# Expert weights read through registers, and the expert stage written out

### Which function is being tuned?

```python
def reference(x, ...):                          # x: 8 sequences of 2048 token ids, below 1250
    h = pe[x]                                   # (8, 2048, 128), f32
    h = h + mlstm(layernorm(h), ...)            # gated linear attention: 8 heads of 32, chunks
    h = h + moe(layernorm(h), Wr, br, W1, b1, W2, b2)
    return h

def moe(x, Wr, br, W1, b1, W2, b2):             # 8 experts, D = 128, hidden size H = 256
    xf = x.reshape(n, d)                        # n = 16384 tokens
    logits = xf @ Wr.T + br
    probs = jax.nn.softmax(logits, axis=-1)
    top2_prob, top2_idx = jax.lax.top_k(probs, 2)
    comb = jnp.zeros((n, e), x.dtype).at[jnp.arange(n)[:, None], top2_idx].add(top2_prob)
    h = jax.nn.gelu(jnp.einsum('nd,edh->enh', xf, W1) + b1[:, None, :], approximate=False)
    o = jnp.einsum('enh,ehd->end', h, W2) + b2[:, None, :]
    return jnp.einsum('ne,end->nd', comb, o)
```

### What was edited?

TensorE reads w2 for L874, and VectorE reads b2, straight from `w2_all` at a register's address, and the copy of w2 is gone. The copy of w1 moves to VectorE, two tiles ahead, into one of four buffers (with two copies before). Registers are loaded four tiles at a time: the expert numbers on TensorE and VectorE, the row addresses on SyncE. The turned rows have four input buffers instead of two. The loops over tiles and over gathers are written out, so that all their waits are on constants. In the part beside the gathers the combine of a step stands ahead of the next four tiles instead of behind them, counted from the index copy that precedes both.

```diff
-    CP = CUTS[1] - CUTS[0]
-    BESIDE = T0[1] // 2 + 4
+    AHEAD = 4
+    BESIDE = T0[1] + 8
...
-        tile_rows = [sb(f"tile_rows{g}", [P, RPT, D]) for g in range(2)]
-        w1_now = [sb(f"w1_now{g}", [P, FH + FK]) for g in range(2)]
-        w2_now = [sb(f"w2_now{g}", [P, FK + 1, D]) for g in range(2)]
+        tile_rows = [sb(f"tile_rows{i}", [P, RPT, D]) for i in range(AHEAD)]
+        w1_now = [sb(f"w1_now{i}", [P, FH + FK]) for i in range(AHEAD)]
...
+        PEELED = 24
+
+        def tile(n):
+            return Step(n // 2, n % 2)
+
+        def experts(engine, first, n):
+
+            _, values = nc.values_load_multi_w_load_instructions(expert_of[0:1, first:first + n], engines=[engine], min_val=0, max_val=NE - 1)
+            return dict(zip(range(first, first + n), values))
...
-            def load_tile(t):
-                row = sp.value_load(row_of[0:1, bass.ds(t.n, 1)], min_val=0, max_val=SLOT_ROWS - TR)
-                kept = [(tile_T, t.before.n + 1)] if t.before.exists else []
-                wait_apart(sp, (schedule_ready, 1), *kept)
-                sp.dma_start(tile_rows[t.g][:, :, :], slot_in[bass.ds(row, TR), :].rearrange("(p r) d -> p r d", r=RPT)).then_inc(tile_rows_in[t.g], 16)
+            def load_tiles(first, between=None):
+
+                _, rows = nc.values_load_multi_w_load_instructions(row_of[0:1, first:first + AHEAD], engines=[mybir.EngineType.SP], min_val=0, max_val=SLOT_ROWS - TR)
+                for i, row in enumerate(rows):
+                    if first:
+                        wait(sp, tile_T, 1, tile(first + i - AHEAD), 1)
+                    sp.dma_start(tile_rows[i][:, :, :], slot_in[bass.ds(row, TR), :].rearrange("(p r) d -> p r d", r=RPT)).then_inc(tile_rows_in[i], 16)
+                    if between is not None:
+                        between(i)
...
+            def beside(n):
+                def between(i):
+                    if i == 0:
+                        load_h1(Step(n // 2, n % 2))
+                    if i == 2 and n >= 2:
+                        store_out(Step(n // 2 - 1, n % 2))
+                return between
+
+            for n in range(NSTEP):
+                if BESIDE + AHEAD * n < NT:
+                    load_tiles(BESIDE + AHEAD * n, beside(n))
+                else:
+                    load_h1(Step(n // 2, n % 2))
+                    store_out(Step(n // 2 - 1, n % 2))
...
             def turn_tile(t):
-                wait_dma(pe_, tile_rows_in, t)
+                pe_.wait_ge(tile_rows_in[t.n % AHEAD], 16 * (t.n // AHEAD + 1))
                 wait(pe_, tile_T_kept, 1, t.before, 1)
                 for r in range(RPT):
-                    last = T.transpose(bank[0][:, t.g * TR + r * P:t.g * TR + (r + 1) * P], tile_rows[t.g][:, r, :], ident[:, :])
+                    last = T.transpose(bank[0][:, t.g * TR + r * P:t.g * TR + (r + 1) * P], tile_rows[t.n % AHEAD][:, r, :], ident[:, :])
                 last.then_inc(tile_T, 1)
...
-                    T.matmul(bank[1 + t.g + 2 * k][:, 0:TR], w1_now[t.g][:, k * P:(k + 1) * P], tile_xT[t.g][:, :], start=True, stop=True).then_inc(hidden_out, 1)
-
-            def contract(t):
+                    T.matmul(bank[1 + t.g + 2 * k][:, 0:TR], w1_now[t.n % AHEAD][:, k * P:(k + 1) * P], tile_xT[t.g][:, :], start=True, stop=True).then_inc(hidden_out, 1)
+
+            def contract(t, e):
                 wait(pe_, gelu_done, FK, t, FK)
-                wait(pe_, w2_picked, 1, t, 1)
                 wait(pe_, expert_biased, 1, t.before, 1)
                 for r in range(RPT):
                     for k in range(FK):
                         last = T.matmul(bank[6 + t.g][:, r * P:(r + 1) * P], hidden[t.g][:, k, r * P:(r + 1) * P],
-                                        w2_now[t.g][:, k, :], start=k == 0, stop=k == FK - 1)
+                                        w2_all[:, bass.ds(e, 1), k * D:(k + 1) * D].rearrange("p o n -> p (o n)"), start=k == 0, stop=k == FK - 1)
                 last.then_inc(expert_out, 1)
...
+            for i in range(NT):
                 if i == 1:
                     wait(pe_, h1_summed, 1, LAST, 1)
-                mlp(Step(i // 2, i % 2))
+                if i == T0[2]:
+                    pe_.wait_ge(schedule_ready, 3)
+                expand(tile(i))
+                if i % AHEAD == 0:
+                    e = {i - 1: e[i - 1]} if i else {}
+                    e.update(experts(mybir.EngineType.PE, i, AHEAD))
+                if i + 1 < NT:
+                    turn_tile(tile(i + 1))
+                if i:
+                    contract(tile(i - 1), e[i - 1])
...
+            def pick_w1(t, e):
+                wait(dve, gelu_done, FK, t.before.before, FK)
+                V.tensor_copy(w1_now[t.n % AHEAD][:, :], w1_all[:, bass.ds(e, 1), :].rearrange("p o n -> p (o n)")).then_inc(w1_picked, 1)
+
+            def bias_expert(t, e):
                 wait(dve, expert_out, 1, t, 1)
                 wait_dma(dve, tile_stored, t.before)
                 V.tensor_tensor(tile_out[t.g][:, :, :], bank[6 + t.g][:, 0:TR].rearrange("p (r d) -> p r d", r=RPT),
-                                w2_now[t.g][:, FK:FK + 1, :].broadcast_to([P, RPT, D]), ALU.add).then_inc(expert_biased, 1)
-
-            def mlp(t):
-                if not is_last_tile(t):
-                    keep_tile(t.next)
-                if t.prev.exists:
-                    bias_expert(t.prev)
+                                w2_all[:, bass.ds(e, 1), FK * D:(FK + 1) * D].broadcast_to([P, RPT, D]), ALU.add).then_inc(expert_biased, 1)
...
+            e = experts(mybir.EngineType.DVE, 0, AHEAD)
+            pick_w1(tile(0), e[0])
+            pick_w1(tile(1), e[1])
+            keep_tile(tile(0))
+            for i in range(NT):
+                if i % AHEAD == 0 and i + AHEAD < NT:
+                    e = {n: e[n] for n in range(max(i - 1, 0), i + AHEAD)}
+                    if i + AHEAD == T0[2]:
+                        dve.wait_ge(schedule_ready, 3)
+                    e.update(experts(mybir.EngineType.DVE, i + AHEAD, AHEAD))
+                beside = (i - BESIDE) // AHEAD if i >= BESIDE and i % AHEAD == 0 else -1
+                if beside >= 0:
+                    cut_slots(tile(beside))
+                if beside >= 1:
+                    combine(tile(beside - 1))
+                if i + 1 < NT:
+                    keep_tile(tile(i + 1))
+                if i + 2 < NT:
+                    pick_w1(tile(i + 2), e[i + 2])
+                if i:
+                    bias_expert(tile(i - 1), e[i - 1])
...
+                if PEELED <= i < PEELED + 4 * NB:
+                    move_slots(*divmod(i - PEELED, 4))
+                if i == PEELED + 4 * NB:
+                    dve.wait_ge(slots_at, NB)
+            bias_expert(tile(NT - 1), e[NT - 1])
+            for n in range((NT - BESIDE) // AHEAD, NSTEP):
+                cut_slots(tile(n))
+                combine(tile(n - 1))
             combine(LAST)
...
             def bend(t):
-                wait(act, w1_picked, 1, t, 1)
                 for k in range(FK):
                     wait(act, hidden_out, FK, t, k + 1)
                     if k == 0:
                         wait(act, expert_out, 1, t.before, 1)
                     A.activation(hidden[t.g][:, k, :], bank[1 + t.g + 2 * k][:, 0:TR], ACT.Gelu,
-                                 bias=w1_now[t.g][:, FH + k:FH + k + 1]).then_inc(gelu_done, 1)
+                                 bias=w1_now[t.n % AHEAD][:, FH + k:FH + k + 1]).then_inc(gelu_done, 1)
 
             def store_tile(t):
                 wait(act, expert_biased, 1, t, 1)
                 act.dma_start(slot_out[bass.ds(t.n * TR, TR), :].rearrange("(p r) d -> p r d", r=RPT), tile_out[t.g][:, :, :]).then_inc(tile_stored[t.g], 16)
 
-            def expert_number(t):
-                return act.value_load(expert_of[0:1, bass.ds(t.n, 1)], min_val=0, max_val=NE - 1)
-
-            def pick_w1(t, e):
-
-                used = [(hidden_out, FK * t.before.n + FK), (gelu_done, FK * t.before.n + FK)] if t.before.exists else []
-                wait_apart(act, (schedule_ready, 1), *used)
-                A.activation(w1_now[t.g][:, :], w1_all[:, bass.ds(e, 1), :].rearrange("p o n -> p (o n)"), ACT.Copy).then_inc(w1_picked, 1)
-
-            def pick_w2(t, e):
-                used = [(expert_biased, t.before.n + 1)] if t.before.exists else []
-                wait_apart(act, (schedule_ready, 1), *used)
-                A.activation(w2_now[t.g][:, :, :].rearrange("p k n -> p (k n)"), w2_all[:, bass.ds(e, 1), :].rearrange("p o n -> p (o n)"), ACT.Copy).then_inc(w2_picked, 1)
-
-            def mlp(t):
-                if not is_last_tile(t):
-                    e = expert_number(t.next)
-                    pick_w1(t.next, e)
-                bend(t)
-                if t.prev.exists:
-                    store_tile(t.prev)
-                if not is_last_tile(t):
-                    pick_w2(t.next, e)
-
```

(79 more changed lines are left out.)

### What did one profiled run look like?

One profiled execution on the slowest core, in us unless ns is written; L12 is line 12 of the kernel. 1 busy time (PEld: TensorE's weight loads), 2 busy tenths in 40 slices (PEclk: granted clock), 3 DMA queues, 4 the chain that ended last, 5 costly groups with the idle time before them and its releaser, 6 DMA issues. The chain is left out here.

```text
span 1927.3 us, 37542 instructions
## 1 busy us (share of the span) xinstructions
PE 1522.3 (79%) x10581; PEld 1241.6 (64%) x10581; DVE 1330.5 (69%) x4260; ACT 926.7 (48%) x2352; POOL 943.5 (49%) x947
## 2 busy tenths in 40 slices
PE   2599989989899898889889888888887778787500
PEld 1377777767677676667767776666776666666400
DVE  4278888888788888888888888787654334444422
ACT  1354555455554555444455544444265555555300
POOL 1323455465554655444555545554330036667676
PEclk8689999999999989989999999999898999999855
DMA  3423233322333234323223332323143346666543
GB/s 92 163 81 121 85 104 111 133 91 96 109 103 132 93 100 122 104 89 121 101 97 111 102 132 92 114 101 101 60 132 96 95 132 180 186 178 185 163 105 88
DMA packets 150870, 221.57 MB, mean 115 GB/s; under 512 B 23455, under 2 KB 127941, under 8 KB 146629
## 3 DMA queue, kind: packets, MB, share of 16 engines
q1 hardware_dynamic: 97925, 123.80, 18.9%
q0 software_dynamic: 30912, 76.07, 14.4%
q10 hardware_dynamic: 21888, 19.93, 3.0%
HBM read 159.24 MB, written 60.48 MB: 114 GB/s over the span
## 5 line engine op out<-in xcount | busy, mean ns | idle before, releaser
L1733 POOL DMA_INDIRECT expert_rows<-slot_out,slot_idx x256 | 244.2, 954 | 234.0 <-DVE slot_idx L1341 152.6
L1684 POOL TENSOR_SCALAR_AFFINE_SELECT decay<-decay 128x2048 f32<-128x2048 f32 x64 | 127.7, 2014 | 462.8 <-DMA decay<-stab_dram 462.8
L1696 POOL DMA_INDIRECT slot_in<-xn,slot_i x256 | 270.0, 1055 | 128.0 <-issue 74.0
L1506 ACT ACTIVATE decay<-decay,cols 128x128 f32<-128x128 f32 x1024 | 311.2, 387 | 17.4 <-POOL decay L1684 17.4
L737 PE MATMUL bank<-v,decay 128*128 128x132 f32 x2048 | 289.2, 289 | 16.6 <-DVE decay L1021 16.6
L737 PEld LDWEIGHTS bank<-v,decay 128*128 128x128 f32 x2048 | 262.6, 200 | 22.4 <-DVE decay L1021 20.2
L866 PE MATMUL bank<-tile_xT,w_now 128*128 128x256 f32 x608 | 171.9, 406 | 67.8 <-ACT w_now L1594 45.5
L1021 DVE TENSOR_TENSOR decay<-bank,decay 128x512 f32<-128x512 f32 x256 | 164.7, 685 | 41.9 <-ACT decay L1506 22.5
L1307 DVE COPY tile_xT<-bank 128x256 f32<-128x256 f32 x152 | 64.4, 424 | 166.8 <-PE bank L857 165.8
L866 PEld LDWEIGHTS bank<-tile_xT,w_now 128*128 128x128 f32 x608 | 105.1, 193 | 95.8 <-issue 65.1
L874 PE MATMUL bank<-w_now,hidden 128*128 128x128 f32 x1216 | 165.7, 280 | 0.6 <-ACT hidden L1580 0.6
(11 more groups left out here) (182 smaller groups left out, 2842.2 us busy)
## 6 DMA issues: line engine op xcount, KB each, us to landing
decay<-stab_dram SPq DMA_DIRECT2D x32, 2048.0 KB, 7.1
tile_rows<-slot_in SPq DMA_DIRECT2D x152, 128.0 KB
slot_out<-tile_out ACTq DMA_DIRECT2D x152, 128.0 KB
h<-h_sb SPq DMA_DIRECT2D x32, 256.0 KB, 3.0
h_again<-h SPq DMA_DIRECT2D x32, 256.0 KB
out<-out_rows SPq DMA_DIRECT2D x32, 256.0 KB, 3.3
slot_in<-xn,slot_i POOLq DMA_INDIRECT x256, 2.2
expert_rows<-slot_out,slot_idx POOLq DMA_INDIRECT x256
```

The lines of the kernel that those rows point to most:

```text
L1506: last = A.activation(e, e, ACT.Exp, bias=cols[st.g][:, 0, b * NH + h:b * NH + h + 1])
L1696: Q.indirect_dma_start(out=slot_in[:, :], out_offset=bass.IndirectOffsetOnAxis(ap=slot_i[st.g][:, j:j + 1], axis=0), in_=xn[st.g][:, j % G ...
L1733: Q.indirect_dma_start(out=expert_rows[st.g][:, j, :], out_offset=None, in_=slot_out[0:rows, :], in_offset=bass.IndirectOffsetOnAxis(ap=sl ...
```

### How fast was the old version?

| | |
|---|---|
| time, median of 3 runs | 1932.07 us (1924.81 to 1933.66) |
| profiled execution: its time, its span | 1929.09 us, 1927.3 us |
| busy: TensorE, VectorE, ScalarE, GpSimd | 79%, 69%, 48%, 49% of the span |
| mean granted TensorE clock | 0.924 |
| 1500 to 1600 us: TensorE, ScalarE busy, DMA share | 79.05 us, 58.76 us, 0.39 |
| 1600 to 1700 us: the same | 80.40 us, 57.22 us, 0.65 |
| 1850 to 1927 us: TensorE, GpSimd busy, DMA share | 0.00 us, 52.42 us, 0.36 |

### What was expected?

The prediction took TensorE to pace the expert tiles, and gathers, combine and following work to pace the cycle beside them. Savings on tiles (18 and 4), cycles (5) and tail (9) gave 1932 - 18 - 4 - 5 - 9 = 1896 us, range 1875 to 1922.

### What happened to the run time?

Slower: a run takes 0.88% more time than it did.

The change made the kernel slower: 1946.02 us (median of 6 runs, 1941.95 to 1951.13) against 1929.0 us for the kernel before (6 runs, 1924.81 to 1933.66). The ratio is 1.0088, with a 95% interval of 1.0065 to 1.0111. The profiled execution has a span of 1940.0 us against 1927.3, so it shows 12.7 us of the loss of 17.

The account below looks back on a forecast made before the run.

Parts of the forecast that it names:

- Tiles without gathers: Expert stage: a tile falls from 2.69 to 2.25 us, saving 18 us ahead of the gathers and perhaps 4 beside routing.
- The register load and addresses on TensorE: Expert tiles: TensorE's own register loads and register addresses were charged 0.15 us per tile, a guess between nothing and 0.4.
- The cycle beside the gathers: Four tiles beside eight gathers: the cycle goes from 11.54 to 11.3 us, saving only 5 us over 22 cycles.
- The first terms: Two cycles beside the gathers: 0.9 + 10 + 2 + 2.3 us, from index copy through gathers and landing to the combine's end.
- the last: Last term of two cycles beside the gathers: 7.5 us from the combine's end to the next index copy.
- The batch boundary: Between the batches, beside the gathers: it may take back some of the 5 us saved; no size given.
- The tail: Gathers after the last tile: 1.40 us each against 1.25 back to back; constant waits save 8 to 12 us, taken as 9.
- The way to the other side: Strongest way to a slower kernel: costly TensorE register work and a stretched cycle, ending at about 1945 us; slower had 0.05.
- Its first condition: Expert tiles, for a slower kernel: register loads and addresses on TensorE cost over 0.6 us per tile.
- Its second: Beside the gathers, for a slower kernel: the combine, directly behind its own gathers, stretches the cycle to 12.3 us.
- The rival that register loads explain the loss: Beside the gathers: register work on VectorE and TensorE makes the cycle long, 12.5 us or more; no chance given.

### Why was the prediction wrong?

The prediction was 1896 us, faster, with a range of 1875 to 1922; the kernel took 1946.0 us and was 0.9% slower. The main cause is that the change also swapped two things on VectorE beside the gathers: it copies the indices of the next step and then combines the step of the cycle just ended, where the kernel before combined the step of the cycle before that. So the combine waits for its own gathers, and everything behind it waits too. The swap alone, put into the kernel before, cost 1.6% (1961.0 us against 1926.9). The changed kernel with the old order (and the residual's loads and stores moved to fit it) took 1910.9 us, 0.8% faster than before. VectorE's register load, 1.10 us ahead of every index copy, is a smaller cause: moved away from the combine alone, it gave 0.3% (1936.8 us).

**Tiles without gathers: nearly right, in part by luck.** The prediction said that taking the weight copies off ScalarE brings a tile from 2.69 to 2.25 us, and that 18 + 4 us are saved ahead of the first gather. Four tiles took 8.74 us (2.19 each), and the first index copy came 19.4 us earlier, against 22 forecast; 1.8 of the 19.4 us were there when the tiles began. The register load and addresses on TensorE, a guess of 0.15 us per tile, cost about 0.2: 8.74 / 4 less the 1.98 us of a tile without a load. The prediction had taken that tile at 2.08 us, so the two errors cancel.

**The cycle beside the gathers: the step that failed.** The prediction saw that the moved combine would wait for its own gathers, and priced two cycles at 0.9 + 10 + 2 + 2.3 + 7.5 = 22.7 us, so a cycle at 11.3 and a saving of 5 us in all. The cycle took 13.03 us instead of 11.55 and lost 32.6 us. The first terms hold: from an index copy at 1646.16 to the first gather 0.9 us, to the end of the last 10.0, to the combine 1.9, the combine 2.3, ending at about 1661.3. The mis-sized term is the last, from the end of the combine to the next index copy, 7.5 us: it took 9.8, until 1671.10. Two things are in it. VectorE's register load stands 1.10 us ahead of the index copy, on the path of both the gathers and the combine; the prediction gave VectorE's loads no price at all. And TensorE had stood 3.65 us and did its next matmuls in 2.08 us instead of 1.03, at the lower of its clocks: VectorE's copies of turned rows, 1.98 us apart otherwise, began 3.01 and 2.37 us apart (1661.20, 1664.21, 1666.58), 1.4 us more. Without these two, 7.3 us are left, close to the 7.5. VectorE also waits for the store of an earlier tile (11.4 us in nineteen cycles), but six of the eight times, and in this pair too, the combine behind it waits for its gathers anyway. A pair of cycles is then 24.9 us here (1646.16 to 1671.10), 12.5 each. The 22 cycles took 12.5 us more than eleven such pairs, and the pair with the batch boundary, 31.1 us, brings about half of that; the rest is spread over pairs of up to 27.8 us with longer waits for gathers.

**The batch boundary: named, not priced.** The prediction said that it "may take some back". The first gathers of the second batch can't start until its last tile is stored, 6.7 us after their indices, and a combine one cycle behind has no room for that: 19.1 us for that cycle, against 12.4 with the old order. That is about 7 of the 33 us.

**The tail: a row misread.** The prediction took 1.40 us per gather in the last 77 us (77 divided by the 55 that the row counts), and hoped to save 9 us by waits on constants. But the stretch also holds the landing, the combine and the store behind the last gather. The first and the last gather of these 77 us in the kernel before:

```profile
1850.72 1.09 POOL L1733 DMA_INDIRECT expert_rows<-slot_out,slot_idx  x1 [0.30 <-issue]
...
1919.80 0.95 POOL L1733 DMA_INDIRECT expert_rows<-slot_out,slot_idx  x1 [0.31 <-issue]
```

These 55 gathers start 1.28 us apart on average already (54 steps in 69.1 us), and the time from the 23rd index copy to the end was 110.3 us before and 109.7 after.

**The way to the other side** was named with nearly the right time, 1945 us, but with a weight far too small, 0.05 for slower. Its first condition, register work of over 0.6 us per tile on TensorE, didn't occur. Its second, the stretched cycle of 12.3 us, did, at 13.0. With one of two conditions met, it is luck that 1945 us lie beside the measured 1946.0. The rival that register loads explain the loss falls as the main cause: moved away from the combine, VectorE's loads gave back 0.3%. Next to an order without waits they are worth 0.9%. The old order and the moved load together took 1896.9 us, so the time that was predicted needs both.

The split of the 33 us between waiting for gathers, the lower clock and the store of tiles isn't settled by these runs: they come and go together. Nor is it settled how much of the gain of the old order in the changed kernel is due to the residual's loads and stores, which moved with it.

### What carries over to other kernels?

When a program is rewritten, compare the order of consumer and producer across iterations, and count how many cycles old the data is at each use: swapping two neighbouring lines can halve that age while each engine's work stays the same. Price such a loop by the sum along the whole ring (issue, gathers, landing, consumer, the work to the next issue), with everything that stands in the same queue, register loads included. And before a stretch's time is divided by a count, check that the work fills the stretch.

### What did the runs show of the hardware?

- A VectorE queue that takes four expert numbers from SBUF spends 1.10 us: one TENSOR_LOAD of 342 ns (median of 38) and four register operations of 186 ns each. On TensorE the same are 332 and 148 ns, and a part hides behind matmuls in flight: 0.4 to 0.6 us of idling are seen. The Trainium skill's page "DMA: Bandwidth & Descriptors" (Latency and other measured facts) gives a tensor load a floor of about 600 ns; here the median is a little over half of that, and the measurement decides.
- A matmul whose moving operand is at a register's address costs no more than one at a fixed address: eight pieces in 1.06 us both before and after.
- TensorE's granted clock over nineteen cycles was 1.00 in the kernel before, 0.88 in the changed one (whose waits for turned rows sum to 59.8 us), 0.94 with the old order of combine and index copy (36.0 us) and 0.99 with VectorE's register load moved as well (18.4 us). The length of a single wait doesn't decide: w1 matmuls took 2.07 us behind a wait of 2.23 us with the old order, and 1.13 us behind one of 2.83 us in the kernel before with the swap alone. The same 76 tiles cost TensorE 183 us of busy time at 0.88 and 169 us at 0.99.
- Taking VectorE's register load, 1.10 us, off a ring that waits for its own gathers gave 0.54 us per cycle (13.03 to 12.49); off a ring that doesn't wait, 1.07 us (11.45 to 10.38).
